# Row normalisation of a two-layer graph kernel in three parts, with small steps and constant fills moved between engines

### What does this kernel compute?

```python
# x: (1354, 128), adj: (1354, 1354), float32
h = maximum(layernorm(x), 0)
x = x + L0(h, adj)           # hyperbolic graph layer:
    # mv = mobius_matvec(weight, h);  h = proj(mobius_add(proj(mv), hyp_bias));  xt = logmap0(h)
    # support = adj @ xt;  relu(logmap0(proj(expmap0(support))));  proj(expmap0(...))
    # norms of rows, tanh, artanh (through ln), square roots of one number per row
h = maximum(layernorm(x), 0)
x = x + L1(h, adj)           # graph attention:
    # q, k, v = h @ Wq.T, h @ Wk.T, h @ Wv.T, each reshaped to (128, 1354, 8)
    # a = softmax(q k^T * 128**-0.5 + adj + adj);  out = (a v).reshape(1354, 1024) @ Wo.T
```

### Which lines change?

- The input rows are loaded in three transfers (tiles 0 to 3, 4 to 7, 8 to 10), and statistics, means and centring go part by part.
- The steps from the statistics to the variance, five linked ones before, are four, put between the first row norms. The two products with the bias stand behind the request for the square root instead of ahead of the steps. 
- TensorE turns a part and maps the part before it alternately; the mapping waits for the weights, not for their product with the bias. Two wide fillers fewer stand ahead of the rows, and two narrow ones fewer behind the support sums.
- ScalarE writes the six constant stretches of the keys (32 partitions x 677 words each) before its first other work; GpSimd wrote them behind the first shifts. VectorE clears the query operands, which GpSimd did.
- GpSimd prepares the paired weights and clears `o_t` before the first shifts, and starts on this when the first step of xt is there.
- ScalarE loads the table of the square root behind the third square instead of the second.

```diff
--- before.py
+++ after.py
@@ -245,6 +245,7 @@
         neg_row_top = sb("neg_row_top", [P, 1])
         neg_top = sb("neg_top", [P, 1])
         top_one = sb("top_one", [1, 1])
+        two_ones = sb("two_ones", [P, 1])
         ident_half = sb("ident_half", [P, P], F16)
         adj_score = [sb(f"adj_score{b}", [P, ADDED]) for b in range(2)]
         adj_halves = adj[:, :, ADDED_AT:EDGES[2]].bitcast(F16)
@@ -289,11 +290,12 @@
         dot_ps = o_ps[:, 0:TILES]
         adj_ps = s_ps[:, 3, :]
 
-        x_loaded, w0_loaded, bias_loaded, w_loaded = sem("x_loaded"), sem("w0_loaded"), sem("bias_loaded"), sem("w_loaded")
+        x_loaded = [sem(f"x_loaded{b}") for b in range(len(ROW_BANKS))]
+        w0_loaded, bias_loaded, w_loaded = sem("w0_loaded"), sem("bias_loaded"), sem("w_loaded")
         adj_loaded = [sem(f"adj_loaded{i}") for i in range(3)]
         adj_mine_loaded, mine_loaded, wo_loaded = sem("adj_mine_loaded"), sem("mine_loaded"), sem("wo_loaded")
         ident_set, pads_set, ones_set, o_pads_set = sem("ident_set"), sem("pads_set"), sem("ones_set"), sem("o_pads_set")
-        stat_set, dve_step = sem("stat_set"), sem("dve_step")
+        two_ones_set, spread_step, stat_set, dve_step = sem("two_ones_set"), sem("spread_step"), sem("stat_set"), sem("dve_step")
         stat_ready, stat_done, scaled = sem("stat_ready"), sem("stat_done"), sem("scaled")
         rows_ready, rows_turned, rows_t_ready = sem("rows_ready"), sem("rows_turned"), sem("rows_t_ready")
         own_squared, mine_ready, mine_turned, kept_ready, blocks_ready = sem("own_squared"), sem("mine_ready"), sem("mine_turned"), sem("kept_ready"), sem("blocks_ready")
@@ -387,7 +389,8 @@
         @block.sync
         def _(sp):
 
-            sp.dma_start(x_rows[:], x.rearrange("(p t) d -> p t d", t=TILES)).then_inc(x_loaded, 16)
+            for b, t0, n in ROW_BANKS:
+                sp.dma_start(x_rows[:, t0:t0 + n, :], x.rearrange("(p t) d -> p t d", t=TILES)[:, t0:t0 + n, :]).then_inc(x_loaded[b], 16)
             sp.dma_start(w0_sb[:, 0:D], w0_t).then_inc(w0_loaded, 16)
             sp.dma_start(bias_b[:], bias.to_broadcast([P, D])).then_inc(bias_loaded, 16)
             sp.dma_start(adj_mine_sb, adj_mine.rearrange("(p t) r -> p t r", t=TILES)).then_inc(adj_mine_loaded, 16)
@@ -532,6 +535,7 @@
                                     base=0, pattern=[[-1, P]], channel_multiplier=1).then_inc(ident_set, 1)
             pool.wait_ge(ident_set, 2)
             nc.gpsimd.memset(o_rows[0][:], 1.0).then_inc(o_pads_set, 1)
+            nc.gpsimd.memset(two_ones[:], TWO_ONES).then_inc(two_ones_set, 1)
             nc.gpsimd.memset(stat[:], 1.0).then_inc(stat_set, 1)
             for k in range(2):
                 nc.gpsimd.memset(v_stage[k][:].rearrange("p (j k) -> p j k", k=VROW)[:, :, H], 1.0).then_inc(ones_set, 1)
@@ -540,11 +544,10 @@
             pool.wait_ge(ones_set, 3)
 
 
-            pads = [buf[:, N:PADN] for buf in k_ops] + [buf[:].bitcast(F32) for buf in q_ops + pair_ops] + [buf[:] for buf in v_sb + part_max]
+            pads = [buf[:, N:PADN] for buf in k_ops] + [buf[:].bitcast(F32) for buf in pair_ops] + [buf[:] for buf in v_sb + part_max]
             for part in pads:
                 nc.gpsimd.memset(part, 0.0).then_inc(pads_set, 1)
-            nc.gpsimd.memset(o_t[:], 0.0).then_inc(o_pads_set, 1)
-            pool.wait_ge(xt_ready, len(ROW_BANKS))
+            pool.wait_ge(xt_ready, 1)
 
             tt, ts = nc.gpsimd.tensor_tensor, nc.gpsimd.tensor_scalar
             A = slice(0, ROWS)
@@ -554,19 +557,13 @@
                 pool.wait_ge(adj_max_ready, t + 1)
                 ts(adj_shift[A, t:t + 1], neg_adj_max[A, t:t + 1], 2.0, 1.0, ALU.mult, ALU.mult).then_inc(adj_shift_ready, 1)
 
-            for t in range(EARLY_SHIFTS):
-                shift_adj(t)
-            pool.wait_ge(adj_shift_ready, EARLY_SHIFTS)
             pool.wait_ge(w_loaded, 32)
             nc.gpsimd.tensor_tensor(wpair_sb[:], wqk_sb[:, 1, :, 1::2], wqk_sb[:, 1, :, 0::2], ALU.subtract).then_inc(wpair_ready, 1)
             pool.wait_ge(wpair_ready, 1)
-            for i, g in enumerate(GROUPS):
-                pool.wait_ge(pads_set, len(pads) + 3 * i)
-                for buf in k_ops:
-                    nc.gpsimd.memset(buf[g + SPLIT_ROWS:g + 2 * SPLIT_ROWS, 0:N].bitcast(F32), TWO_ONES).then_inc(pads_set, 1)
-            pool.wait_ge(pads_set, PADS)
-
-
+            nc.gpsimd.memset(o_t[:], 0.0).then_inc(o_pads_set, 1)
+            pool.wait_ge(o_pads_set, 2)
+            for t in range(EARLY_SHIFTS):
+                shift_adj(t)
             ts(ident_half[:], ident[:], 1.0, 1.0, ALU.mult, ALU.mult).then_inc(ident_half_set, 1)
 
             def split_adj(t):
@@ -678,6 +675,12 @@
                     exp_part(exps[0] // 2, exps[0] % 2)
                     exps[0] += 1
 
+            act.wait_ge(two_ones_set, 1)
+            for g in GROUPS:
+                for buf in k_ops:
+                    rows = slice(g + SPLIT_ROWS, g + 2 * SPLIT_ROWS)
+                    nc.scalar.activation(buf[rows, 0:N].bitcast(F32), two_ones[rows, :].to_broadcast([SPLIT_ROWS, N // 2]), ACT.Copy).then_inc(pads_set, 1)
+
             for b, t0, n in ROW_BANKS:
                 act.wait_ge(rows_turned, b + 1)
                 nc.scalar.activation(rows_t[:, t0:t0 + n, :], s_ps[:, b, 0:n * D].rearrange("p (t r) -> p t r", r=D)[:, :, 0:ROWS],
@@ -692,8 +695,7 @@
             answer(st("ln"), st("ln_arg"), ACT.Ln)
             for bank in ROW_BANKS[1:]:
                 square_bank(*bank)
-                if bank[0] == 1:
-                    load_table(ACT.Sqrt)
+            load_table(ACT.Sqrt)
             answer(st("mn", B), st("ms", B), ACT.Sqrt)
             answer(st("th", B), st("arg", B), ACT.Tanh)
             answer(st("n1"), st("s"), ACT.Sqrt)
@@ -839,33 +841,45 @@
 
 
             link(nc.vector.memset(o_ps[:], 0.0))
+            for buf in q_ops:
+                nc.vector.memset(buf[:].bitcast(F32), 0.0).then_inc(pads_set, 1)
             dve.wait_ge(stat_set, 1)
 
 
-            dve.wait_ge(x_loaded, 16)
-            for t in range(TILES):
-                ins = nc.vector.bn_stats(row_stats[A, t, :], x_rows[A, t, :])
-            link(ins)
-            link(tt(st("mean2"), row_stats[A, :, 1], row_stats[A, :, 4], ALU.add))
             for b, t0, n in ROW_BANKS:
-                stt(out=centred[A, t0:t0 + n, :], in0=st("mean2")[:, t0:t0 + n].unsqueeze(2).to_broadcast([ROWS, n, D]), scalar=-0.5,
-                    in1=x_rows[A, t0:t0 + n, :], op0=ALU.mult, op1=ALU.add).then_inc(rows_ready, 1)
+                dve.wait_ge(x_loaded[b], 16)
+                for t in range(t0, t0 + n):
+                    ins = nc.vector.bn_stats(row_stats[A, t, :], x_rows[A, t, :])
+                link(ins)
+                part = slice(t0, t0 + n)
+                link(tt(st("mean2")[:, part], row_stats[A, part, 1], row_stats[A, part, 4], ALU.add))
+                stt(out=centred[A, part, :], in0=st("mean2")[:, part].unsqueeze(2).to_broadcast([ROWS, n, D]), scalar=-0.5,
+                    in1=x_rows[A, part, :], op0=ALU.mult, op1=ALU.add).then_inc(rows_ready, 1)
+
+            def rows_norm(t):
+
+                return stt(out=square[A, t, :], in0=centred[A, t, :], scalar=0.0, in1=centred[A, t, :], op0=ALU.max, op1=ALU.mult,
+                           accum_out=stat[A, at_stat["hs"], t:t + 1])
+
+
+            tt(st("diff"), row_stats[A, :, 1], row_stats[A, :, 4], ALU.subtract).then_inc(spread_step, 1)
+            stt(out=st("m2"), in0=row_stats[A, :, 2], scalar=D * LN_EPS, in1=row_stats[A, :, 5], op0=ALU.add, op1=ALU.add).then_inc(spread_step, 1)
+            dve.wait_ge(rows_ready, len(ROW_BANKS))
+            rows_norm(0)
+            dve.wait_ge(spread_step, 2)
+            stt(out=st("diff"), in0=st("diff"), scalar=0.25, in1=st("diff"), op0=ALU.mult, op1=ALU.mult).then_inc(spread_step, 1)
+            rows_norm(1)
+            dve.wait_ge(spread_step, 3)
+            stt(out=st("var"), in0=st("m2"), scalar=1.0 / D, in1=st("diff"), op0=ALU.mult, op1=ALU.add)
+            for t in range(2, TILES):
+                ins = rows_norm(t)
+            ask(ins)
             dve.wait_ge(w0_loaded, 16)
             dve.wait_ge(bias_loaded, 16)
             stt(out=mine_relu[:, 0, :], in0=w0_sb[:, 0:D], scalar=1.0, in1=bias_b[:], op0=ALU.mult, op1=ALU.mult,
                 accum_out=w0_sb[:, D:D + 1]).then_inc(w0_ready, 1)
             link(stt(out=mine_relu[A, 1, :], in0=bias_b[A, :], scalar=1.0, in1=bias_b[A, :], op0=ALU.mult, op1=ALU.mult,
                      accum_out=stat[A, at_stat["ms"], TILES:B]))
-            link(tt(st("diff"), row_stats[A, :, 1], row_stats[A, :, 4], ALU.subtract))
-            link(tt(st("m2"), row_stats[A, :, 2], row_stats[A, :, 5], ALU.add))
-            link(stt(out=st("diff"), in0=st("diff"), scalar=D / 4.0, in1=st("diff"), op0=ALU.mult, op1=ALU.mult))
-            link(tt(st("m2"), st("m2"), st("diff"), ALU.add))
```

(31 more changed lines are left out.)

### Where does the old version spend its time?

How to read it: one execution, slowest core, us unless ns; L and a number is a source line. 1 busy time by engine, 2 the same in 40 slices (tenths; PEclk the granted TensorE clock), 3 DMA queues, 4 the chain that set the end, 5 groups by cost and what they waited for, 6 DMA issues and landing times. The chain is left out here.

```text
span 402.3 us, 9452 instructions; the slowest of 8 cores (401.2 to 402.3 us)
## 1 busy us (share of the span) xinstructions
PE 391.2 (97%) x3211; PEld 161.5 (40%) x3211; DVE 377.3 (94%) x933; ACT 363.5 (90%) x630; POOL 339.6 (84%) x284
## 2 busy tenths in 40 slices
PE   6999998999999999999999999999999999999997
PEld 2756943443333333333333333333333333333344
DVE  3888899899999999999999999999999999999783
ACT  1768899699999999999999999999999999998881
POOL 7005267399999999999999999999999999999991
PEclk9899999999999999999999999999999999999999
DMA  5999335611111101010201010101010101010100
GB/s 170 269 332 328 107 94 117 128 43 22 32 24 26 30 22 31 20 32 21 40 11 40 12 38 12 41 11 40 13 40 10 40 12 39 16 43 15 30 2 10
DMA packets 25181, 23.76 MB, mean 59 GB/s; under 512 B 18703, under 2 KB 21817, under 8 KB 24622
## 3 DMA queue, kind: packets, MB, share of 16 engines
q1 hardware_dynamic: 25134, 23.16, 22.4%
HBM read 19.55 MB, written 3.51 MB: 57 GB/s over the span
## 5 line engine op out<-in xcount | busy, mean ns | idle before, releaser
L614 POOL TENSOR_TENSOR ring<-ring,adj_sb 124x722 f32<-124x722 f32 x176 | 302.6, 1735 | 7.2 <-ACT ring L805 2.0
L805 ACT ACTIVATE ring<-t_ps 124x842 f32<-124x842 f32 (+1 forms) x176 | 146.5, 832 | 0.0
L1343 PE MATMUL o_ps<-ring,v_sb 124*9 124x339 f32 (+4 forms) x1408 | 133.1, 450 | 1.1 <-DVE o_sb L1072 0.7
L1035 DVE TENSOR_REDUCE part_max<-s_ps 128x1 f32<-128x510 f32 (+1 forms) x171 | 114.2, 668 | 0.9 <-PE s_ps L1287 0.6
L1044 DVE CUSTOM_DVE_ANT_0 diff<-s_ps,diff 128x422 f32<-128x422 f32 (+1 forms) x171 | 101.3, 592 | 1.1 <-ACT diff L749 0.6
L1315 PE MATMUL t_ps<-q_ops,k_ops 64*128 64x512 f16 (+1 forms) x440 | 101.0, 381 | 0.4 <-ACT ring L805 0.2
L749 ACT ACTIVATE diff<-s_ps 128x422 f32<-128x422 f32 (+1 forms) x171 | 90.3, 528 | 5.7 <-PE s_ps L1278 2.8
L1287 PE MATMUL s_ps<-k_ops,q_ops 63*128 63x510 f16 (+1 forms) x171 | 71.9, 421 | 0.0
L1278 PE MATMUL s_ps<-pair_ops,q_ops 63*128 63x422 f16 (+1 forms) x171 | 66.7, 390 | 0.2 <-ACT diff L749 0.2
L1296 PE MATMUL s_ps<-k_ops,q_ops 63*128 63x422 f16 (+1 forms) x171 | 62.2, 364 | 0.7 <-DVE part_max L1044 0.6
L1065 DVE TENSOR_TENSOR ring<-t_ps,adj_sb 124x512 f32<-124x512 f32 x88 | 60.2, 684 | 1.9 <-ACT t_ps L810 1.7
(11 more groups left out here) (212 smaller groups left out, 375.6 us busy)
## 6 DMA issues: line engine op xcount, KB each, us to landing
adj_sb<-in_adj_t SPq DMA_DIRECT2D x2, 2708.0 KB, 24.5
k_ops<-k_split SPq DMA_DIRECT2D x68, 42.3 KB, 2.0
q_ops<-q_split SPq DMA_DIRECT2D x32, 84.6 KB, 2.4
adj_sb<-in_adj_t SPq DMA_DIRECT2D x1, 2031.0 KB, 33.6
ring<-in_wqk SPq DMA_DIRECT2D x1, 1024.0 KB, 11.8
ring<-in_adj_mine SPq DMA_DIRECT2D x1, 1001.0 KB, 11.5
v_sb<-v_rows SPq DMA_DIRECT2D x17, 47.6 KB
o_cols<-o_sb SPq DMA_DIRECT2D x45, 11.9 KB
```

The lines of the kernel that those rows point to most:

```text
L614: tt(probs[t][A, cols], probs[t][A, cols], adj[A, t, cols], ALU.mult).then_inc(pool_probs, 1)
L805: nc.scalar.activation(probs[i][A, first:EDGES[2]], pair_ps[A, first:EDGES[2]], ACT.Exp, scale=SCALE).then_inc(exp_done, 1)
L1035: nc.vector.reduce_max(part_max[h % 2][:, s, 1:2], max_ps(m)[0][2], AX_X).then_inc(singles_maxed, 1)
L1343: ins = mm(o_ps[32 * c:32 * c + VROW, at:at + w], v_sb[b][0:ROWS, t * VROW:(t + 1) * VROW], probs[t][0:ROWS, c0:c0 + w], start=t == 0, sto ...
```

### What were the times without the change?

| what | value |
|---|---|
| time, median of 3 (lowest to highest) | 404.25 us (403.86 to 405.17) |
| the profiled execution: time | 404.13 us |
| the profiled execution: span of the slowest core | 402.3 us |
| spans of the eight cores | 401.2 to 402.3 us |
| busy share PE / DVE / ACT / POOL | 97% / 94% / 90% / 84% |
| granted TensorE clock, 15 to 20 us | 0.79 |
| granted TensorE clock, 28 to 402 us | 1.00 |
| busy share of the DMA engines, 6.6 to 15 us | 0.93 |
| busy share of the DMA engines, 15 to 28.7 us | 1.02 |
| busy share of the DMA engines, 75 to 402 us | 0.12 |

### What was expected?

The prediction took the opening to be bound by a chain through VectorE's short steps, with everything behind moving along. It summed -0.75 + 0.1 + 0.6 to about nothing and predicted 404.2 us, range 402.0 to 406.0.

### Faster or slower?

Run time went up by 0.53%.

The changed kernel takes 406.31 us (405.68 to 406.66) against 403.98 us for the kernel before in the same executions: a ratio of 1.0053, 95% interval 1.0043 to 1.0064. It is slower by 0.5%. The profiled execution took 406.62 us.

A forecast was written before the change was run, and what follows sets the result against it.

The forecast's parts named there:

- xt (the vectors that the first layer sums) about 4 us earlier: Opening, VectorE's chain: 3 us off by statistics and centring under the transfer, 1 us by variance steps between the norms.
- Most of it lost at the adjacency: VectorE's adjacency maxima: first transfer lands at 28.2 us, so a start at 28.73 us can come only 0.4 us earlier.
- 0.1 us later: Start of VectorE's adjacency maxima: two more issues ahead of the big transfers may take the 0.4 us back; counted +0.1 us.
- 0.75 us from the constant fill: Two VectorE steps beneath GpSimd's fill, 0.45 and 0.62 us, estimated at 0.16 us each without it; 0.75 us saved.
- The clock: "0 to 2 us, 0.6 on average": TensorE's wait before turning the new rows grows from 0.87 to about 5 us; a clock fall slows turning and first projections.

### Why was the prediction wrong?

The prediction was 404.2 us in 402.0 to 406.0, and the kernel took 406.31 us, 0.5% slower than before. The main cause is TensorE's clock: the earlier support sums left TensorE waiting up to 3.83 us for VectorE before it could turn the new rows. In the profiled execution its clock fell to half speed on three of eight cores, and the slowest core paid some 2.3 us. Closing that wait with matmuls whose results nobody reads took the changed kernel from 406.31 to 404.61 us; leaving such matmuls out of the kernel before, and changing nothing else, made it 406.49 instead of 404.06 us. A second loss of about 0.8 us, which the prediction did not have at all, lies behind the first score, the matmul with which the attention starts.

**xt (the vectors that the first layer sums) about 4 us earlier.** Right in kind, too large. Slowest core against slowest core xt is written from 24.11 us instead of 27.53, so 3.4 us; median against median of the cores it is 2.5 us (24.15 against 26.65). Statistics and centring of the first parts run while the others are still on their way, and the links between the variance steps are hidden behind row norms.

**Most of it lost at the adjacency.** Right. VectorE waits 2.4 to 3.0 us for the first adjacency transfer on seven of eight cores, and 0.28 us on core 5, whose transfer landed early and whose span was 399.6 us. The first maxima start 0.4 us earlier on the slowest core where the prediction had counted 0.1 us later. (Its own numbers, a landing at 28.2 and a start at 28.73 us, leave 0.5 us of room and not 0.4.) With that transfer issued ahead of the attention's weights the changed kernel took 401.91 us; the same order in the kernel before took 404.06 us, no gain. So parts and transfer order pay together: 2.1 us under before, of which neither alone gives any.

**0.75 us from the constant fill.** Right for the two steps, a little large for the path. The two VectorE steps fell from 0.45 and 0.62 us to 0.17 us each. From the first maxima to the turning of the new rows the slowest core takes 10.86 instead of 11.44 us, so 0.6 us arrive. With the fills back on GpSimd, in the kernel with the early transfer, the steps took 0.47 and 0.73 us, and the last core's first score came 0.8 us later. The Trainium skill, in "GPSIMD Engine Reference", section 8, says that GpSimd shares its SBUF interfaces with VectorE and contends with VectorE instructions in a two-port mode or with two SBUF inputs. The traces show the two steps, which have one such input, stretched beside the fills; in which mode they ran is not shown. Steps of 91 x 2 with two inputs kept their 0.16 us beside the same fills, which write and read nothing, so the second condition did not show here.

**The clock: "0 to 2 us, 0.6 on average".** This is the step that failed. The mechanism was named, and the wait (about 5 us expected, 3.3 to 3.8 measured on seven cores) was of the right kind, but the cost was put in as an average over falling and not falling. On a core where the clock falls the price is paid in full: on core 4 turning takes 0.87 instead of 0.63 us, the filler behind it 2.40 instead of 1.28, the first projections 3.88 instead of 2.82, and the first score comes at 56.40 instead of 53.63 us on core 0, of which 0.44 us are a later turn. That leaves 2.77 - 0.44 = 2.3 us (1.6 us on core 6, 2.4 on core 7). And the time is that of the slowest of eight cores, so one falling core is enough to pay it. No execution was without one: in each of the six, two to eight cores have a mean clock of 0.992, while in most executions of the kernel before no core is under 0.996. Set in whole, the sum -0.75 + 0.1 + 2.3 is 1.65 us, 405.6 us. That would still lie inside the range; the missing term below takes the kernel out of it.

The Trainium skill, in "TensorE: Matmul & The Clock Gate", Part 1, knows two states of the clock, 1.2 and 2.4 GHz, and lets idleness bring the lower one. The traces agree: the granted clock is 0.50 from 39 to 43 us on core 4 and 1.00 on core 0, which did the same work.

**A term that was missing.** The prediction let everything behind the opening move with it unchanged, and this failed too. Behind the first score all eight cores need about 0.8 us more than before (348.0 to 348.4 against 347.3 to 347.6 us) for the same work. Two pauses with no wait before them account for most of it: ScalarE's of 0.17 us near 101 us and VectorE's of 0.44 us near 269 us, neither of which the kernel before has on any core. Counted from the first score and averaged over the cores, the changed kernel lags by nothing until ScalarE's pause and by 0.2 us behind it; it loses another 0.35 us at VectorE's. Taking the six fills out of ScalarE's stream removed the first and shortened the stretch by 0.3 us; taking the three clears out of VectorE's removed the second, by 0.3 us too. Each edit left the other engine's pause where it was, so each pause hangs on its own engine's instructions; that their number decides it is an inference.

The runs do not show what happens inside a pause. The Trainium skill, in "Runtime: NRT & Kernel Launch", section Instruction fetch mechanics, describes an engine's instructions as refilled in blocks while it runs, at a cost that it calls mostly hidden. The traces fit that and do not prove it: on all eight cores an 8 KB transfer of instructions starts 0.6 to 1.0 us behind the end of each pause. With VectorE's clears taken out it starts 1.1 us behind the same instruction and there is no pause; in the kernel before 1.4 to 1.7 us, and none. So a transfer at such a place does not cost a pause by itself. The remaining 0.2 us are the balance of smaller steps, most of them between 235 and 290 us behind the first score; in one of them TensorE waits 0.20 to 0.28 us for a transfer of maxima on four cores, which no core did before. Their cause is open.

The books of the slowest core: maxima earlier -0.4 us, shorter steps behind them -0.6, clock +2.3, together a first score at 56.40 instead of 55.04 us, +1.4 us; stretch behind it 348.4 - 347.3 = +1.1 us; in all the 2.5 us between the spans of 404.8 and 402.3 us. Without the fall the first part is 53.63 - 55.04 = -1.4 us on core 0, and 0.8 us behind it would have left the kernel slightly faster. The changed kernel with the fillers put back came out at 404.61 us all the same (ratio to before 0.9989 to 1.0042), because in its profiled execution two cores got their adjacency late (first score 54.89 us).

### What carries over to other kernels?

Before counting a shorter prologue as a gain, look for the transfer that lands next on the engine's path; if it lands where the work now ends, move it forward in the same change. When one engine gets ahead of another, look at what TensorE does in the new wait, and size its fillers to the new gap and not to the old one. A cost that either happens or not is entered whole, once the slowest of several cores sets the time.

### What did the runs show of the hardware?

- Waits of almost the same length end differently from core to core: after 3.29 to 3.41 us cores 0 to 3 kept the full clock, core 6 lost it after 3.33 us (and only 1 us behind the wait's end), cores 4 and 7 within waits of 3.80 and 3.83 us, and in the kernel before without its fillers all eight lost it within 6.69 to 7.32 us. In the run with more fillers a wait of 1.72 us (core 6) left it at full.
- Fillers do more than they seem to: six wide and three narrow matmuls nobody reads are worth 2.4 us to the kernel before (406.49 us without them, 404.06 us with them).
- The landing of the same transfer varies between cores of one execution, from 25.8 to 28.3 us in the changed kernel, and the latest core decides.
- Moving a few instructions of an engine in the first 10 us can bring a pause of 0.2 to 0.4 us, more than 90 us later, where there was none before: ScalarE's 0.17 us went with six instructions, VectorE's 0.44 us with three.
